# Moving DMA casts of the down phases behind the first three output tiles

## The edit

The casts that were issued ahead of tile 0 now come behind it, and the following ones move back by one place: three behind tile 0, two behind tile 1 and two behind tile 2 in passes 0, 1 and 2; one behind tile 0 and one behind tile 1 in pass 3. The number, the order and the contents of the casts stay as they are, and so do those issued in the gate and up phases (`CAST_GROUPS`).

```diff
-CAST_DOWN = {B: (-1, -1, 0, 0, 1, 1, 2) for B in range(3)}
-CAST_DOWN[3] = (-1, 0)
+CAST_DOWN = {B: (0, 0, 0, 1, 1, 2, 2) for B in range(3)}
+CAST_DOWN[3] = (0, 1)
```

## The program it belongs to

```python
wg, wu, wd = (w.astype(x.dtype) / 127.0 for w in (w_gate, w_up, w_down))
h = silu(x @ wg.T) * (x @ wu.T)          # 3072 hidden units
ffn = h @ wd.T                           # 1024 columns
# per layer:  x = x + layernorm(attn(layernorm(x)));  x = x + layernorm(ffn(layernorm(x)))
```

## The kernel as it stood

| what | value |
|---|---|
| time, median of 3 | 2561.92 us (2560.05 to 2564.9) |
| profiled execution: its time, span of its slowest core (core 1) | 2564.0 us, 2562.5 us |
| spans of the 8 cores | 2542.2 to 2562.5 us |
| TensorE busy | 2493.8 us, 97% |
| GpSimd busy | 1024.6 us, 40% |
| software DMA queue (the casts and weight loads) | 54.53 MB, 17.4% of 16 engines |
| hardware DMA queue | 386.85 MB, 47.0% of 16 engines |
| TensorE idle before L390, waiting for ScalarE L1194 | 20.0 us in 20 waits, longest 4.2 us |
| down phases of passes 0, 1, 2, 3, 5 lie in | 738 to 825, 977 to 1069, 1219 to 1308, 1459 to 1546, 1764 to 1853 us |
| pass 1: casts issued by GpSimd at | 980.87 (two), 1006.99 (two), 1021.59 (two), 1032.71 us (one) |
| pass 1: first load of the next pass issued on SyncE's queue | 981.10 us |

### One profiled run, no edit

How to read it: one execution, slowest core, us unless ns; L and a number is a source line. 1 busy time by engine, 2 the same in 40 slices (tenths; PEclk the granted TensorE clock), 3 DMA queues, 4 the chain that set the end, 5 groups by cost and what they waited for, 6 DMA issues and landing times.

```text
span 2562.5 us, 41407 instructions; the slowest of 8 cores (2542.2 to 2562.5 us)
## 1 busy us (share of the span) xinstructions
PE 2493.8 (97%) x12844; PEld 1167.4 (46%) x12844; DVE 1461.0 (57%) x3423; ACT 886.6 (35%) x1247; POOL 1024.6 (40%) x709
## 2 busy tenths in 40 slices
PE   7999999999999999999999999999999999999997
PEld 4444445444444444444444444444444444444443
DVE  4445344544456765676667665675677657574433
ACT  3443243321112442244224332553245325423420
POOL 0012112110006773577458620220577557653432
PEclk9999999999999999999999999999999999999999
DMA  9578768329966896787868755865467356544521
GB/s 186 120 147 152 125 105 155 105 71 236 232 213 175 205 246 159 196 215 219 177 194 240 214 183 197 211 173 180 167 193 223 138 177 197 168 176 133 173 83 72
DMA packets 150839, 444.04 MB, mean 173 GB/s; under 512 B 14592, under 2 KB 20736, under 8 KB 150624
## 3 DMA queue, kind: packets, MB, share of 16 engines
q1 hardware_dynamic: 120528, 386.85, 47.0%
q0 software_dynamic: 30096, 54.53, 17.4%
HBM read 397.03 MB, written 134.48 MB: 207 GB/s over the span
## 4 chain that ended last, share of the span: by engine, by line
PE 78%; DVE 7%; DMA 6%; issue 5%; POOL 2%; ACT 1%; DVEq 0%; SPq 0%; POOLq 0%; ACTq 0%
PE PS L523 24%; PE PS L614 21%; PE PS L561 12%; PE PS L457 5%; PE PS L412 4%; PE PS L400 4%; PE PS L433 4%; DMA A<-s_gu 3%; PE PS L390 1%; PE PS L491 1%; DVE NY L837 1%; DMA A<-xa 1%; DVE BNS L806 1%; POOL A L1527 1%; DMA A<-wvt 1%
## 5 line engine op out<-in xcount | busy, mean ns | idle before, releaser
L523 PE MATMUL PS<-A 128*128 128x512 bf16 x4032 | 879.4, 379 | 10.9 <-DVE A L1026 4.6
L614 PE MATMUL PS<-A 128*128 128x512 bf16 x3072 | 670.8, 379 | 0.0
L523 PEld LDWEIGHTS PS<-A 128*128 128x128 bf16 x4032 | 391.0, 98 | 497.4 <-issue 34.1
L614 PEld LDWEIGHTS PS<-A 128*128 128x128 bf16 x3072 | 299.4, 98 | 356.5 <-issue 1.4
L1560 POOL TENSOR_TENSOR A<-A 128x1024 f32<-128x1024 f32 x63 | 148.5, 2357 | 516.4 <-DVE A L1072 398.4
L561 PE MATMUL PS<-A 128*128 128x512 bf16 x1536 | 341.5, 380 | 5.4 <-DMA A<-s_gu 3.4
L1497 POOL TENSOR_TENSOR A<-A 128x512 bf16<-128x512 f32 x144 | 182.8, 1270 | 274.9 <-DVE A L988 274.9
L1198 ACT ACTIVATE A<-PS 128x512 bf16<-128x512 f32 (+5 forms) x246 | 174.4, 726 | 272.3 <-PE PS L400 107.4
L1486 POOL TENSOR_TENSOR A<-A 128x1024 f32<-128x1024 f32 x32 | 75.2, 2350 | 423.0 <-ACT A L1250 423.0
L561 PEld LDWEIGHTS PS<-A 128*128 128x128 bf16 x1536 | 147.6, 98 | 183.9 <-issue 14.1
L1194 ACT ACTIVATE A<-A,NB,RS 128x1024 bf16<-128x1024 f32 x96 | 114.7, 1233 | 250.5 <-DVE NB L858 250.5
(11 more groups left out here) (130 smaller groups left out, 2681.3 us busy)
## 6 DMA issues: line engine op xcount, KB each, us to landing
A<-s_gu SPq DMA_DIRECT2D x144, 640.0 KB, 5.5
A<-s_gu SPq DMA_DIRECT2D x240, 256.0 KB, 5.7
A<-x_in SPq DMA_DIRECT2D x64, 512.0 KB, 11.9
A<-xa SPq DMA_DIRECT2D x64, 512.0 KB, 9.5
A<-xc SPq DMA_DIRECT2D x64, 512.0 KB, 5.2
s_gu<-A SPq DMA_DIRECT2D x48, 640.0 KB, 5.6
s_gu<-gu POOLq DMA_DIRECT2D x48, 512.0 KB, 12.4
xa<-A SPq DMA_DIRECT2D x32, 512.0 KB, 5.0
```

The source lines that it names most:

```text
L523: ins = pe.matmul(b, A[:, w + cc * 128:w + (cc + 1) * 128], A[:, x + cc * 512:x + (cc + 1) * 512], start=(fresh and cc == 0), stop=(cc == ...
L614: ins = pe.matmul(b, A[:, H0 + hc * 1024 + t * 128: H0 + hc * 1024 + (t + 1) * 128], A[:, WD0 + hc * 1024 + dh * 512: WD0 + hc * 1024 + (d ...
```

## Expected

The prediction took TensorE to bound the down phases. Gains of 6.1 us in pass 1 and about 1.3 us in pass 2 made 7.4 us; less 1.5 us given back, this led to 2556 us, range 2551 to 2562.5.

## Measured

Run time stayed within half a per cent, down by 0.4%.

| | before | after |
|---|---|---|
| time, median of 10 runs | 2564.81 us | 2554.09 us |
| ratio to before | 1 | 0.996, 95% interval 0.9952 to 0.9969 |
| profiled execution: slowest core's span | 2562.5 us (core 1) | 2548.6 us (core 4) |
| spans of the 8 cores | 2542.2 to 2562.5 us | 2539.5 to 2548.6 us |
| TensorE idle before L390, waiting for L1194 (slowest core) | 20.0 us in 20 waits | 11.6 us in 13 |

The change makes the kernel 0.3 to 0.5% faster. Executions in which one die ran at a lower clock are left out of every ratio here, though not out of the medians, so that the median of one experiment is unusable (2588.43 us, with a ratio of 1.0006), and of the profile with four casts ahead of tile 0 only cores 0 to 3 are read.

What follows compares the result with a forecast made beforehand.

Steps and rivals of the forecast that it cites:

- The cause: Start of the next down phase: casts take DMA time ahead of the first two residual tiles, which come 5 to 8 us late.
- Pass 0, counted among the phases that the casts act in: Down phase of pass 0: listed among four phases where casts act, at most 0.9 us to give, counted as nothing.
- Pass 1, forecast 6.1 us: Down phase of pass 1: TensorE's 4.24 us stop and the slow transposes and matmuls behind it go, gaining 6.1 us.
- Pass 2, forecast 1.3 us: Down phase of pass 2: of 3.3 us TensorE waiting, 2.0 stays as in a phase without casts; gain about 1.3 us.
- Pass 3, forecast nothing: Down phase of pass 3: at most 0.9 us to give, so no gain was counted.
- The giving back, forecast 1.5 us: Other slow cores wait less in pass 2, and casts bunched behind tiles 0 and 2 cost a little: 1.5 us off.
- The rival: Later, bunched casts delay other residual pairs or gate and up chunks: about 2568 us; slower by over 0.2% had chance 0.07.
- The price of a cast: First residual pair's load on the chain: 12.98 us with two casts ahead, 7.64 with one, 5.15 with none.

## Review

### Why the prediction was right, and where its terms were off

The kernel became faster: 2554.09 us against 2564.81 us, ratio 0.996 (0.9952 to 0.9969). The forecast was 2556 us from a base of 2561.92, a gain of 5.9 us; the measured one is 10.7 us by the medians, and 7.9 to 12.3 us by the interval. Direction and main cause were right, the sum was too small.

**The cause.** At the start of the down phases of passes 1, 2 and 3 GpSimd issued two, two and one casting DMAs at the same moment as SyncE's queue issued the eight residual tiles of the next pass. The forecast said that they delay the first two tiles, which VectorE must measure before TensorE can transpose them. It is so: in pass 1 the second tile is measured at 994.59 us before and at 986.77 us after, the phase starting at 973.8 us in both, and TensorE's stop of 4.24 us is gone. With the casts ahead of tile 0 put back alone the kernel took 1.0006 times the time before, and with all casts in their old places but those ahead of tile 0 held until the two tiles had landed it took 0.9963 times. On the cores that lose most the second tile's load takes 12.3 to 13.3 us in pass 1 before, 5.2 to 6.2 us after, and 6.2 to 6.6 us with the casts held. So the main cause of the 10.7 us is the collision of these casts with the first two loads, and neither GpSimd's order nor the new places of the other casts.

**Pass 0, counted among the phases that the casts act in.** This step was wrong. Its casts "ahead of tile 0" are issued 58 us before its down phase (680.2 against 738.6 us on core 1), so they meet no residual tile, and the phase lasts 86.6 us on every core before and after. As the forecast counted nothing for this pass, the number did not suffer.

**Pass 1, forecast 6.1 us.** Right: on the profiled core the phase went from 94.9 to 88.3 us, 6.6 us. The forecast added to the wait the slow transposes and matmuls behind it (2.14 us where 1.06 is usual, 11.26 where 10.52 is). The granted clock was 0.52 from 1000.6 to 1002.6 us, right behind the stop, 0.50 up to 1004.0 us and 0.99 over the 6 us after that. So the transposes ran at the lower of TensorE's two levels, 1.2 instead of 2.4 GHz, and took twice as long. The Trainium skill's page "TensorE: Matmul & The Clock Gate", section "Part 1: The HAM clock gate", says that the clock halves on idleness and returns with work. The trace agrees: the stop of 4.24 us had such a tail, and stops of 0.5 us had none.

**Pass 2, forecast 1.3 us.** This is the mis-sized term. It measured 4.0 us on the profiled core (92.3 to 88.3), 4.1 us on core 2, 3.6 on core 6 and 2.0 on core 4. The forecast took 3.3 us of waiting and kept 2.0 of it, the waiting in a phase without casts, as a floor that would stay. That phase was also misnamed: 1764 to 1853 us is the down phase of pass 4, not 5. Its waits did stay (2.4 us on core 4 after), but they belong to that phase. In passes 1 and 2 the changed kernel has no wait for the normalised tiles on any core, so all 3.3 us were the casts'.

**Pass 3, forecast nothing.** It gave 0.8 to 1.3 us, though its waits summed to 0.9 us at most on the profiled core. On that core the phase shrank by a little more than its waits, 1.3 against 0.9 us. It had a cast ahead of tile 0 like the others, so counting nothing had no ground in its rows.

**The giving back, forecast 1.5 us.** It did not happen. Between the down phases of passes 1, 2 and 3 the gate and up phases last 146.5 to 147.0 us after, and 146.5 to 148.2 us before, over all cores. The one between passes 0 and 1 varies from core to core, by the same amount in both: 146.9 to 152.4 us after, 146.8 to 152.3 us before. The rival, waits of 2 to 3 us in three passes from the bunched casts and 2568 us in all, did not appear: on the slowest core L523 (the gate and up matmuls of passes 1 to 3) has no wait for a weight chunk; on core 7 of the same execution it has 3.9 us in three waits, and core 4 of before had 5.5 us in two. On the profiled core the forecast of 5.9 us so fell short of the 11.9 us that the three phases gave by 0.5 us in pass 1, 2.7 in pass 2, 1.3 in pass 3 and the 1.5 us taken off.

**The price of a cast.** The forecast read 12.98, 7.64 and 5.15 us of load on the chain as two, one and no cast ahead, a price per cast. With none ahead the pair did come 7.8 us earlier, as forecast; the price per cast did not hold. With one cast ahead in passes 0 to 2 the time was 0.9986 of before, so about two thirds of the loss stays (by the interval of 0.9973 to 0.9999 a third to all of it), and the down phase of pass 1 still lasts 92.7 to 94.4 us on the slow cores; with four ahead the pair's delay was the same as with two (TensorE stopped for 3.33 us on core 0). The second tile's load in pass 1 took 10.8 to 12.4 us with one cast, 12.3 to 13.3 with two and 12.1 to 12.6 with four. These times fit loads that share the DMA engines with the cast at the head of its queue, while further casts wait behind it: with two ahead, the first landed 13.2 us after its issue, together with the pair, and the second 18.4 us after, some 5 us behind the pair. The Trainium skill's page "DMA: Bandwidth & Descriptors", section "Queues, rings and completion order", says that each DMA engine goes round the queues that have work for it, a packet at a time. By that rule further casts in the same queue take nothing from the loads as long as the first one runs; the runs with two and four casts agree. Against one cast, two still cost about 1.7 us more in pass 1 (93.6 against 95.3 us, means of the four longer cores), and no run shows why.

The casts also differ. Those of pass 1 are of int32 weights (`s_gu`); those at the start of passes 2 and 3 are blocks of f32 weights (`s_l1w`), which the forecast did not notice. GpSimd's timeline of the kernel before shows the first casts of passes 0 to 3 (core 1):

```profile
680.24 1.17 POOL L1445 DMA_DIRECT2D s_gu<-gu  x2
...
980.87 1.14 POOL L1445 DMA_DIRECT2D s_gu<-gu  x2
...
1223.00 1.14 POOL L1453 DMA_DIRECT2D s_l1w<-wk  x2
...
1462.30 0.59 POOL L1453 DMA_DIRECT2D s_l1w<-wo  x1
```

The one in pass 3 landed in 8.1 us and the first of pass 2 in 10.8 us, against 13.2 us in pass 1. So the 7.64 us of pass 3 could not stand for "one cast" of the other kind.

Four casts ahead cost 1.004 all the same. In pass 0 they go out long before the down phase and hit the weight chunks of gate and up: 8.8 us of waits there on core 0. For the change itself this was worth little: between 670 and 738 us the kernel before waits 0.9 us for a weight chunk on core 1 and 1.5 us on core 4, and the changed kernel nowhere.

### What to carry to other kernels

In this kernel a background transfer showed no cost in the down phases until it shared the engines with a load that someone waited for at once. Look for the first load of a phase that an engine stands idle on, and issue background work behind its landing, by place or by a wait on its semaphore; both gave the same here. Do not price such a collision per transfer: here the first one in the queue cost most of it, and leaving one of two in place kept about two thirds of the loss. And check where a program point lies in time: "ahead of tile 0" was the start of the down phase in three passes and 58 us earlier in the fourth.

### What the hardware showed that was not expected

The two cores of a pair fare differently. In the four profiles with casts that meet the loads, one core of (0,1), (2,3), (4,5) and (6,7) loses 4 to 8 us in pass 1 to the casts and the other about 2 us, and which one it is changes from run to run (1, 2, 4 and 6 before; 0, 2, 4 and 7 with the casts put back; with four casts ahead only the first two pairs are read). The cores that lose more are those that reach the phase later than their partner. The Trainium skill's page "HBM Reference", section "Specifications (TRN2)", says that the two cores of a pair share the bandwidth of their HBM. The pairs in these profiles agree with that, but no run here stopped the partner's casts, so that they hit the other core's loads is only argued.

Pass 1 loses more than pass 2 with the same table (94.9 against 92.3 us on core 1). The table is the same, the casts are not: the second tile's load took 13.0 us beside the int32 casts of pass 1 and 10.5 us beside the f32 casts of pass 2. The rows show this difference, but no run exchanged the two kinds.

Casts take much engine time for what they carry. In this kernel every transfer of the software queue is a cast from a 4-byte type to bf16, the weight loads into SBUF too. Over the whole span this queue moved 54.53 MB in 17.4% of the 16 engines' time, which is 54.53 MB / (0.174 x 2562.5 us) = 122 GB/s; the hardware queue moved 386.85 MB in 47.0%, 321 GB/s. But the profile lists a cast with what it writes. It reads twice that, 244 GB/s by the same sum, which is an estimate, so by bytes read the gap is much smaller.
